# Sending one batch's tokens to their experts through DRAM in a fused attention and mixture-of-experts kernel

**Profiler page.** One profiled execution on the slowest core, in us unless ns is written; L12 is line 12 of the kernel. 1 busy time (PEld: TensorE's weight loads), 2 busy tenths in 40 slices (PEclk: granted clock), 3 DMA queues, 4 the chain that ended last, 5 costly groups with the idle time before them and its releaser, 6 DMA issues.

```text
span 485.8 us, 7076 instructions
## 1 busy us (share of the span) xinstructions
PE 454.2 (93%) x2540; PEld 291.2 (60%) x2540; DVE 402.7 (83%) x684; ACT 239.6 (49%) x322; POOL 136.5 (28%) x166
## 2 busy tenths in 40 slices
PE   0658999999999999999999999999999999999997
PEld 0647655656565555556565655555554656988875
DVE  5799887889898988887898889888878584777866
ACT  1759554656556555556564565556554343512000
POOL 4535313344351705232322415142323200000000
PEclk9979899999999999999999999999999999999999
DMA  8814115123322514052242316041322900000011
GB/s 198 225 65 45 16 19 97 31 37 57 75 45 23 120 12 66 9 122 43 25 85 48 50 17 130 2 67 17 50 44 23 281 23 23 23 1 0 2 43 43
DMA packets 36273, 28.00 MB, mean 58 GB/s; under 512 B 16744, under 2 KB 30064, under 8 KB 36240
## 3 DMA queue, kind: packets, MB, share of 16 engines
q0 software_dynamic: 6320, 8.53, 15.5%
q1 hardware_dynamic: 29920, 19.03, 13.6%
HBM read 17.98 MB, written 1.11 MB: 39 GB/s over the span
## 4 chain that ended last, share of the span: by engine, by line
PE 77%; DVE 10%; ACT 5%; DMA 4%; issue 3%; POOL 1%; SPq 0%; DVEq 0%; ACTq 0%
PE psum L1000 21%; PE psum L987 18%; PE psum L1131 9%; PE psum L948 8%; PE psum L971 6%; PE psum L929 5%; PE psum L1009 3%; DMA k_rot<-k_sin 3%; PE psum L1043 2%; DVE probs L686 2%; DVE psum_acc L697 2%; ACT psum_acc L390 1%; PE psum L1036 1%; DMA attn_T<-in_ctx_dram 1%; DVE bn L574 1%
## 5 line engine op out<-in xcount | busy, mean ns | idle before, releaser
L350 POOL DMA_DIRECT2D k_rot<-k_sin x128 | 112.5, 1494 | 234.7 <-DVE k_rot L656 234.7
L457 ACT ACTIVATE probs<-psum 128x1024 f32<-128x1024 f32 x128 | 126.0, 1024 | 25.3 <-PE psum L987 25.3
L697 DVE TENSOR_TENSOR psum_acc<-psum_acc,probs 128x1024 f32<-128x1024 f32 x96 | 117.4, 1223 | 2.2
L1000 PE MATMUL psum<-probs,v_sb 128*64 128x512 f32 x512 | 116.9, 598 | 0.0
L686 DVE TENSOR_SCALAR probs<-probs 128x1024 f32<-128x1024 f32 x128 | 89.1, 706 | 31.2 <-ACT probs L457 31.2
L1000 PEld LDWEIGHTS psum<-probs,v_sb 128*64 128x64 f32 x512 | 33.9, 136 | 66.3 <-issue 60.3
L987 PE MATMUL psum<-q_hi,k_hi 64*128 64x512 f32 x256 | 57.5, 446 | 4.5 <-ACT probs L457 3.4
L987 PE MATMUL psum<-q_hi,k_lo 64*128 64x512 f32 x256 | 50.9, 393 | 0.0
L987 PE MATMUL psum<-q_lo,k_hi 64*128 64x512 f32 x256 | 50.8, 393 | 0.0
L987 PEld LDWEIGHTS psum<-q_hi,k_hi 64*128 64x128 f32 x256 | 24.0, 184 | 41.5 <-issue 30.3
L971 PE MATMUL psum<-wv_h,ctxT_h 128*128 128x256 f32 x128 | 36.5, 285 | 0.0
(11 more groups left out here) (136 smaller groups left out, 731.2 us busy)
## 6 DMA issues: line engine op xcount, KB each, us to landing
k_rot<-k_sin POOLq DMA_DIRECT2D x128, 64.0 KB, 3.5
rden_b<-rden_scratch SPq DMA_DIRECT2D x32, 128.0 KB, 3.1
attn_T<-in_ctx_dram SPq DMA_DIRECT2D x4, 512.0 KB, 6.9
wqk_raw<-in_L_xattn_Wq_dram SPq DMA_DIRECT2D x8, 256.0 KB, 3.3
wqk_raw<-in_L_xattn_Wkv_dram SPq DMA_DIRECT2D x8, 256.0 KB, 4.2
wv_raw<-in_L_xattn_Wkv_dram SPq DMA_DIRECT2D x8, 256.0 KB, 4.4
W_nat<-in_L_ffn_W_dram SPq DMA_DIRECT2D x1, 2048.0 KB, 12.2
x_sb<-in_x_dram SPq DMA_DIRECT2D x2, 512.0 KB, 4.9
```

The costliest lines, as they stand in the source:

```text
L350: pool.dma_start(k_rot[to, half, :], k_sin[of, half, :], accum_op=ALU.add).then_inc(k_swapped[half], 16)
L457: nc.scalar.activation(probs[:, c % P_SLOTS, :, :], scores[c % 2], ACT.Exp, scale=SCALE).then_inc(exp_done, 1)
L697: nc.vector.tensor_tensor(psum_acc[:, u % 2, :], prev, chunk(c), ALU.add).then_inc(summed, 1)
L1000: last = nc.tensor.matmul(o_ps[head_rows(h), :], v_sb[:, u // 2 % 2, j, at + h * DHEAD:at + (h + 1) * DHEAD], probs[:, c % P_SLOTS, h, :], ...
```

**Starting point.**

| | before |
|---|---|
| time, median of 3 | 488.19 us |
| profiled execution, its time / its span | 487.64 / 485.8 us |
| TensorE matmul busy | 454.2 us (93%) |
| VectorE busy | 402.7 us (83%) |
| ScalarE busy | 239.6 us (49%) |
| GpSimd busy | 136.5 us (28%) |
| moved by DMA | 28.00 MB |

**Task.**

```python
# x: (2, 512, 256) tokens; ctx: (2, 1024, 256); 16 heads of 64; 8 experts
x = x + cross_attention(layernorm(x), ctx)         # softmax over clipped scores, rotary keys, then @ Wo + bo
t = layernorm(x).reshape(1024, 256)                # the tokens of both batches, in order
probs = softmax(t @ wg)                            # (1024, 8)
mask = one_hot(argmax(probs), 8)
place = cumsum(mask, axis=0) - mask                # the token's place in its expert's queue
mask = mask * (place < 128)                        # 1024 // 8 places for each expert; later tokens are dropped
gate = sum(probs * mask, axis=-1)
# each kept token is multiplied by its own expert's matrix only:
x = x + gate * (t @ W[expert].T + b[expert])       # a dropped token gets 0 here
```

**Modification.** The first batch's four tiles are no longer multiplied by all experts. Each token's normalised row is written by an indirect DMA into a table in DRAM at expert times 128 plus its place (dropped tokens go to spare rows), the table is read back with one block of 128 rows for each expert, transposed, split, multiplied by that expert's matrix alone, and given its bias. The results are stored to DRAM, and another indirect DMA gathers each token's row. The first batch's output projection runs in units 9 to 12, one tile in each, and its layer norm, gate and places within units 13 to 15. The second half of the last unit's keys is projected half a unit sooner. The attention probabilities have four buffers and not six, and the adding of bo and the zeroing of the table are DMAs on GpSimd's queue. The second batch goes on as before.

```diff
-        P_SLOTS = 6
+        P_SLOTS = 4
...
+        sent_rows = nc.dram_tensor("sent_rows", [SPARE + N, DIM], FP32, kind="Internal").ap()
+        made_rows = nc.dram_tensor("made_rows", [SPARE, DIM], FP32, kind="Internal").ap()
...
+                if u == PAIRS:
+
+                    sp.wait_ge(q_done, PAIRS)
+                    for h in range(2):
+                        for k in range(KT):
+                            r = 4 * h + 2 * k
+                            sp.dma_start(late[h][:, k, 0:N].rearrange("p (r n) -> p r n", n=DIM),
+                                         Wo_v[:, r:r + 2, :]).then_inc(wo_loaded, 16)
...
+                    sp.wait_ge(v_done, V_PIECES * GROUPS)
                     sp.dma_start(W_nat[:, :, :], W_v).then_inc(W_loaded, 16)
+                    for h in range(2):
+                        sp.dma_start(late[h][:, :, N:2 * N],
+                                     b[4 * h:4 * h + 4, :].rearrange("(o k e) n -> o k (e n)", o=1, k=KT)
+                                     .broadcast_to([PART, KT, 2 * DIM])).then_inc(biases_loaded, 16)
                 if u > 0:
                     spread_sums(u - 1)
             turn_sums(LAST)
             spread_sums(LAST)
+            sp.wait_ge(rows_sent, 16 * NTB)
+            sp.dma_start(rows[:, :, :], sent_rows[0:SPARE, :].rearrange("(e p) n -> p e n", p=PART)).then_inc(rows_loaded, 16)
+            sp.wait_ge(rows_made, E // 2)
+            sp.dma_start(made_rows.rearrange("(e p) n -> p e n", p=PART), made[:, :, :]).then_inc(rows_stored, 16)
             parts = [(0, 4), (4, 6), (6, 7), (7, 8)]
...
                 for half in range(HALVES):
                     add_swapped(w, half)
-                if 2 <= w < 2 + NT // 2:
-                    for t in range(2 * (w - 2), 2 * (w - 2) + 2):
-                        last = nc.gpsimd.tensor_tensor(x_sb[:, t, :], x_sb[:, t, :], bo_b[:, :], ALU.add)
-                    last.then_inc(bias_added, 1)
+                if w == 2:
+                    pool.dma_start(x_sb[:, :, :], bo_b[:, :].unsqueeze(1).broadcast_to([PART, NT, DIM]),
+                                   accum_op=ALU.add).then_inc(bias_added, 16)
+                if w == 6:
+                    pool.wait_ge(zeros_made, 1)
+                    pool.dma_start(sent_rows[0:SPARE, :].rearrange("(e p) n -> p e n", p=PART),
+                                   zeros[:, :].unsqueeze(1).broadcast_to([PART, E, DIM])).then_inc(rows_zeroed, 16)
+
+            pool.wait_ge(rows_zeroed, 16)
+            pool.wait_ge(slots_made, 1)
+            for t in range(NTB):
+                pool.indirect_dma_start(sent_rows, bass.IndirectOffsetOnAxis(ap=to_slot[:, t:t + 1], axis=0),
+                                        x_1n0[:, t, :], None).then_inc(rows_sent, 16)
+
+            pool.wait_ge(rows_stored, 16)
+            for t in range(NTB):
+                pool.indirect_dma_start(got[:, t, :], None, made_rows,
+                                        bass.IndirectOffsetOnAxis(ap=from_slot[:, t:t + 1], axis=0)).then_inc(rows_got, 16)
...
+                        high_k(LAST, 1)
+                    if jj == 2 and u == LAST:
+                        exp_logits(0)
...
+            def choose_slots():
+
+                ts, _ = slices(0)
+                dve.wait_ge(consts_made, 6)
+                ranks = psum[:, 5, 0:NTB * E].rearrange("p (t e) -> p t e", e=E)
+                then(nc.vector.tensor_copy(spare[:, :], spare_i[:, :]))
+                dve.wait_ge(ranks_done, 1)
+                nc.vector.scalar_tensor_tensor(out=keep[:, :, :], in0=ranks, scalar=float(CAP), in1=mask[:, ts, :],
+                                               op0=ALU.is_lt, op1=ALU.mult)
+                then(nc.vector.tensor_tensor(slot_e[:, :, :], ranks, slot0_of[:, :].unsqueeze(1).broadcast_to([PART, NTB, E]),
+                                             ALU.add))
+                nc.vector.reduce_sum(kept[:, :], keep[:, :, :], AX.X)
+                then(nc.vector.tensor_tensor(slot_e[:, :, :], slot_e[:, :, :], keep[:, :, :], ALU.mult))
+                nc.vector.tensor_tensor(gate_kept[:, :], gate[:, ts], kept[:, :], ALU.mult)
+                nc.vector.tensor_tensor(slot_any[:, :], spare[:, :], kept[:, :], ALU.mult)
+                then(nc.vector.reduce_sum(slot[:, :], slot_e[:, :, :], AX.X))
+                nc.vector.tensor_copy(from_slot[:, :], slot[:, :])
+                then(nc.vector.tensor_tensor(slot_any[:, :], spare[:, :], slot_any[:, :], ALU.subtract))
+                then(nc.vector.tensor_tensor(slot_any[:, :], slot_any[:, :], slot[:, :], ALU.add))
+                nc.vector.tensor_copy(to_slot[:, :], slot_any[:, :]).then_inc(slots_made, 1)
+
+            def add_first(t):
+
+                dve.wait_ge(bias_added, 16)
+                dve.wait_ge(wo_first_done, t + 1)
+                nc.vector.tensor_tensor(x_sb[:, t, :], den_ps[:, 0:DIM], x_sb[:, t, :], ALU.add).then_inc(x10_made, 1)
+                dve.wait_ge(x10_made, t + 1)
+                nc.vector.bn_stats(bn[:, t, :], x_sb[:, t, :]).then_inc(x10_squared, 1)
+
+            def first_var():
+                dve.wait_ge(x10_squared, NTB)
+                for t in range(NTB):
+                    last = nc.vector.bn_aggr(mv[:, t, :], bn[:, t, :])
+                then(last)
+                add_eps(slice(0, NTB))
+
+            def normalise_first():
+                inverse_std(slice(0, NTB), 5)
+                for t in range(NTB):
+                    normalise(x_1n0, x_sb, t, 0).then_inc(x10n_made, 1)
...
+                    if jj == 0 and w == LAST:
+                        rope_terms(LAST, 1)
...
+                    if jj == 3 and 0 <= u - FIRST_WO < NTB:
+                        add_first(u - FIRST_WO)
+                    if jj == 0 and u == FIRST_WO + NTB:
+                        first_var()
+                    if jj == 2 and u == FIRST_WO + NTB:
+                        normalise_first()
+                    if jj == 3 and w == LAST:
+                        low_k(LAST, 1)
+                    if jj == 1 and u == LAST:
+                        choose(0)
+                    if jj == 3 and u == LAST:
+                        make_gates(0)
+                        choose_slots()
...
-            def low_x1T(g):
-                cols = slice(g * N, (g + 1) * N)
+            def low_rows(g):
+                k, h = divmod(g, 2)
+                dve.wait_ge(rows_high, g + 1)
+                part = slice(h * BANK, (h + 1) * BANK)
+                nc.vector.tensor_tensor(rowsT_l[:, k, part], psum[:, g, :], rowsT_h[:, k, part].bitcast(FP32),
+                                        ALU.subtract).then_inc(rows_low, 1)
+
+            def make_rows(ep):
+
+                dve.wait_ge(biases_loaded, 32)
+                dve.wait_ge(rows_weighed, ep + 1)
+                nc.vector.tensor_tensor(made[:, 2 * ep:2 * ep + 2, :].rearrange("p e n -> p (e n)"), psum[:, ep, :], bias_pair(ep),
+                                        ALU.add).then_inc(rows_made, 1)
+
+            def finish_first():
+                for t in range(NTB):
+                    dve.wait_ge(rows_got, 16 * NTB)
+                    nc.vector.scalar_tensor_tensor(out=acc[:, t, :], in0=got[:, t, :], scalar=gate_kept[:, t:t + 1],
+                                                   in1=x_sb[:, t, :], op0=ALU.mult, op1=ALU.add).then_inc(tile_made, 1)
...
+            for g in range(4):
+                low_W(g)
             invert_sums(LAST)
-            x1_normalise(0)
-            for g in range(E // 2):
-                low_W(g)
-            for n in range(2):
-                add_part(NTB + n)
-            for g in range(E // 2, E):
+            for t in range(NTB, NTB + 2):
+                add_part(t)
+            for g in range(4, E):
                 low_W(g)
             norm_heads(LAST)
-            low_x1T(0)
-            for n in range(2, NTB):
-                add_part(NTB + n)
-            choose(0)
-            weigh_tokens(0)
-            x1_stats(1)
-            x1_normalise(1)
-            add_experts(0)
-            add_experts(1)
+            for g in range(4):
+                low_rows(g)
+            for t in range(NTB + 2, NT):
+                add_part(t)
+            x1_stats()
+            for ep in range(2):
+                make_rows(ep)
+            x1_normalise()
+            for ep in range(2, E // 2):
+                make_rows(ep)
+            low_x1T()
             choose(1)
-            add_experts(2)
-            weigh_tokens(1)
-            low_x1T(1)
-            add_experts(3)
-            for t in range(NTB):
-                add_bias(t)
+            make_gates(1)
+            weigh_tokens()
             add_experts(NTB)
+            add_experts(NTB + 1)
+            finish_first()
             add_bias(NTB)
-            for t in range(NTB + 1, NT):
-                add_experts(t, with_bias=True)
+            add_bias(NTB + 1)
+            add_experts(NTB + 2, with_bias=True)
...
```

(167 more changed lines are left out.)

287 lines of the change are left out of this document (149 added, 138 removed).

**Predicted.** The prediction took TensorE to bound the kernel where the change acts. It summed 488 - 16 us of TensorE work + 9 us of waits = 481, less a little, and forecast 480 us, 8 in 10 between 472 and 488.

**Outcome.** Run time went up by 0.65%.

| | before | after |
|---|---|---|
| time, median | 488.19 us | 491.34 us |
| ratio to before, 95% interval | | 1.0065, 1.0037 to 1.0092 |
| profiled execution, its time / its span | 487.64 / 485.8 us | 494.08 / 492.2 us |
| TensorE matmul busy | 454.2 us | 447.6 us |
| TensorE's mean granted clock, profiled execution | 0.989 | 0.965 |

The changed kernel is about 3 us slower, where I had forecast 8 us faster. The profiled execution of after is 2.7 us above its median, and its clock is the lowest of seven executions (the other six have 0.972 to 0.979), so its trace shows somewhat more of the clock's loss than the median holds.

The account below looks back on a forecast made before the run.

Parts of the forecast that it names:

- TensorE's own work falls by 16 us: Expert products: four tiles at 5.5 us and about 1 us of bias products go; 5.5 us of blocks, 1.8 us of transposes come.
- Moving the projection is neutral: First batch's output projection, gate and transposes cost in the attention loop what they saved behind it.
- the four buffers cost nothing: Attention loop: with four probability buffers the exponential starts about 1 us later, which the order of TensorE's list should hide.
- the strongest way to a slower kernel: Loop loses half a microsecond per unit (16), 1 MB transfers delay key swaps several microseconds, longer DRAM trip: 492 us; slower 0.12.
- The trip through DRAM costs about 5 us: After the loop: rows take 14 to 16 us, TensorE has only 3.5 + 6 us of work, so about 5 us idle.
- The trip's own length: After the loop: four indirect writes, then a 1 MB read landing in about 7 us, together 14 to 16 us.
- The last unit leaves 1 us to VectorE: Last unit of the attention loop: stripped of its output projection, it loses 1 us to VectorE.
- Norm and weights of the second batch cost 3 us more: After the loop: second batch's norm and its first tile's weights are less covered than before, 3 us.
- the sum: Whole kernel: 488 us before, less 16 us of TensorE work, plus 9 us of waits, gives 481, less a little.

**Why the prediction was wrong.**

**The main cause.** The change does save TensorE's work, but it takes from TensorE's list the products that had covered other engines' delays, and leaves the list in an order in which it meets each of these delays with nothing to do. In the profiled execution TensorE waited 12.6 us from 395 us on, where it had waited 0.3 us before, and behind the waits its products took about 9.5 us longer at a lower clock. With the same instructions in another order, and no other change, the waits are 2.4 us and the kernel took 479.72 us, 1.9% less than before and 11.6 us less than the changed kernel. About 10 of these are the waits: executions at the same mean clock of 0.979 took 489.37 and 489.85 us in the changed kernel and 479.72 to 480.05 us in the other order.

**TensorE's own work falls by 16 us: right.** Four tiles of experts at 5.5 us, half of the bias products (1.9 us, where I had said 1) and one transposition of weights (0.4 us) are gone; the products by block (5.75 us) and the transposes of the rows (1.9 us) are new: 16.6 us. Yet TensorE's last product ended at 488.67 us and not at 482.32, 6.35 us later. So some 23 us were given back in the profiled execution.

**Moving the projection is neutral, and the four buffers cost nothing: right.** Units of the loop with no output projection take 22.06 us before and after, units with one tile of it 25.6 us. The 1 MB transfers on GpSimd's queue were part of the strongest way to a slower kernel. The first of them did hold up the four key swaps behind it, to 7.3 to 8.8 us from 2.4 to 4.4, but TensorE waited for none of them, and no unit got longer.

**The trip through DRAM costs about 5 us: wrong.** Reading the block of rows from x, with no wait for the indirect writes, gave 491.90 us against 491.34. The trip's own length, 14 to 16 us, was estimated rightly: 15.2 us. But in the profiled execution the rows landed at 433.4 us, 1 us before the low parts of the experts' matrices, for which the same transposes waited 2.0 us. I had set the trip against 9.5 us of work behind the loop, and left out that this work would itself be late and slow: in that execution a 2.2 us wait for the last unit's normed heads, and 7.97 us for a projection of 6.1.

**The last unit leaves 1 us to VectorE: wrong, this is the step that failed first.** It was a wait of 3.6 us for the mask (to which expert each token of the first batch goes), and the weighings of values behind it took 6.03 us instead of 3.65. The unit had held 14 us of output projection, under which the way of the softmax sums' reciprocals through DRAM and VectorE's sums were hidden. Without it TensorE asked for the mask at 407.9 us and VectorE made it at 411.3. Part of that was the order of transfers: the 4 KB store of the reciprocals took 7.36 us behind loads of 2 MB and 1 MB, where 1.4 to 1.7 us is usual, and VectorE stood 2.9 us in front of it. In the trace before the same store also stood behind the loads (issued at 380.35, its dependent at 389.04), but 14 us of projection lay over it. With the loads issued behind the store the wait fell to 1.5 us, but the wait for the heads grew from 2.2 to 2.7 us, and the time was 490.24 us, with an interval that overlaps the changed kernel's. The Trainium skill says on the page "DMA: Bandwidth & Descriptors", section "Two DMAs through the same engine are not ordered", that the descriptors in one queue of one DMA engine start in order. By that rule the small store starts only behind what was issued ahead of it, and the traces agree: 7.36 us behind the loads, 1.4 us ahead of them. They do not rule out that the loads slow whatever moves beside them: in the trace before, the key swaps issued beside such loads on another queue, GpSimd's, landed after 6.5 to 6.9 us, where 3.5 us is the median. No run separates the two.

**Norm and weights of the second batch cost 3 us more: right in kind, too small.** The two waits for VectorE's weighted sums of the experts' products were 3.1 us, those for the added projection and ahead of the gate 1.7 us.

**What the prediction did not have: the clock.** I took every product at its length before, which put the clock at nothing in the sum. In the profiled execution products behind the waits ran at a granted clock of 0.50 to 0.83: output projection 7.97 us for 6.2, first tile of experts 7.93 for 5.5, last tile 7.34 for 5.5, gate 2.77 for 1.7, transposes 1.42 for 0.9, and about 1.8 us in the weighings (0.6 us of the loss there is a wait); together about 9.5 us. With 12.6 + 0.6 us of waits that is 22.7 of the 23 us. So in the trace this is the larger part of the miss: waits of 13.2 us where the sum had 9, and 9.5 us of slower products where it had nothing. At the median I estimate some 6.5 us for the clock: 488.19 - 16.6 + 13.2 is 484.8 us, if the waits are those of the trace, and 491.34 were measured. With products for nothing put into the waits the clock was 1.00 in three of the four stretches that had been low, so the waits have a part in it; but that kernel took 490.65 us, with an interval that overlaps the changed kernel's. Nor do the waits settle it: with the other order and the block of rows read from x, the waits in the trace were those of the other order alone, and yet half a tile of experts took 5.32 us at 0.50 where it took 2.89 at full clock. What decides between the two is open. The Trainium skill describes on the page "TensorE: Matmul & The Clock Gate", section "HAM oscillation — how this bites in real kernels", a kernel whose TensorE falls back to half clock in its waits for data, so that each next batch of products starts slow. This trace agrees in kind, with 0.64 behind the 3.6 us wait. It also has 0.50 behind a wait of 0.8 us, and the trace of the other order has full clock behind a wait of the same 0.8 us.

**What to carry to other kernels.**

When work is taken from the engine that bounds a kernel, list what that work had covered: for each wait at that point, when does the releasing engine finish in the trace before, and what will the bounding engine have left to do until then. If the answer is nothing, move independent work of its own list into the gap before judging the change; here the same instructions gave 491.34 us in one order and 479.72 us in the other. Issue small transfers on which a chain hangs ahead of large loads that are needed only later; here that took 2.1 us off one wait, and no time that is clear of the noise by itself.

**What the runs showed of the hardware that was not expected.**

- TensorE's clock fell behind short waits in some places and not in others: 0.50 in the stretch that began 2.7 us after a wait of 0.8 us, 1.00 behind a wait of 1.5 us in the kernel with the loads reordered. It also differs between executions of one order: with all waits the same, the stretch behind the 0.8 us wait had 1.00 in one trace and 0.50 in the other. The mean clock of the other order's five executions was 0.979 to 0.989, with 475 us at 0.989 and 479 to 480 us at 0.979 to 0.986.
- An indirect DMA of 128 rows of 1 KB took 1.0 to 1.3 us of issue on GpSimd and 2.8 us from issue to landing, writing as well as gathering. Four writes and the 1 MB read took 15.2 us, from the first write's issue (418.2) to the landing of the block of rows (433.4), and in that execution none of it was on the path.
- 1 MB accumulated into SBUF by DMA took 11.1 us, twice the 5.6 us of a plain write of 1 MB to DRAM from the same queue. The four 64 KB transfers issued behind it on that queue landed after 7.3 to 8.8 us, those behind the plain write after 2.4 to 4.8 us.
